# A cleared scratch tile and a wait between any two gathers of a graph kernel's second layer

### What does this kernel compute?

```python
def _tensor_product(x1, x2, weights):        # x1: (E, 128) gathered rows, x2: (E, 9) attributes
    ...
        seg = jnp.einsum('uvw,ijk,eui,evj->ewk', weights[k], _W3J[k], x1s, x2s, optimize='optimal') * _NORM[k]
        out = out.at[:, e:f].add(seg.reshape(E, mo * (2 * lo + 1)))
...
i, j = (edge_index[0], edge_index[1])        # edge_index = stack([src, dst])
summand = _tensor_product(x[i], edge_attr, [w0, w1, w2, w3, w4])
out = jax.ops.segment_sum(summand, j, num_segments=x.shape[0])
return out / float(np.sqrt(NUM_NEIGHBORS))
...
x = _layernorm(x + _L0_gnn_ref(x, src, dst, edge_weight, L0_gnn_W), axis=-1)
x = _layernorm(x + _L1_gnn_ref(x, edge_index, edge_attr_9, L1_gnn_w0, ...), axis=-1)
```

### Which lines change?

After each gather of the second layer GpSimd also clears a tile of 16 floats per partition, waits for the semaphore of that clearing, and increments a semaphore of its own, before it takes the next gather. Nothing reads the tile.

```diff
         feat = sb("feat", [P, R, D], F32)
+        spacer = sb("spacer", [P, 16], F32)
...
         pool_turn = sem("pool_turn")
+        spaced = sem("spaced")
...
                                 feat[:, t, :], None, x1,
                                 bass.IndirectOffsetOnAxis(ap=ids[t // H][:, t % H:t % H + 1], axis=0),
                             ).then_inc(feat_in[t], 16)
+                            nc.gpsimd.memset(spacer[:], 0.0).then_inc(spaced, 1)
+                            pool.wait_ge(spaced, u * R + t + 1)
+                            pool.sem_inc(pool_turn, 1)
```

### What does the profiler show before the change?

One profiled execution on the slowest core, in us unless ns is written; L12 is line 12 of the kernel. 1 busy time (PEld: TensorE's weight loads), 2 busy tenths in 40 slices (PEclk: granted clock), 3 DMA queues, 4 the chain that ended last, 5 costly groups with the idle time before them and its releaser, 6 DMA issues. The chain is left out here.

```text
span 7073.0 us, 88693 instructions
## 1 busy us (share of the span) xinstructions
PE 4241.6 (60%) x20708; PEld 3309.9 (47%) x20709; DVE 2002.9 (28%) x4415; ACT 1282.1 (18%) x3653; POOL 5185.2 (73%) x4168
## 2 busy tenths in 40 slices
PE   5555556555555555555554566666656666666665
PEld 4444444444444444444443455555545555454544
DVE  4222222222222222222222322222222222222224
ACT  2222222222222222222221200000000000000002
POOL 5888888888888888888887666666666666666664
PEclk7666666666667666666666677656776766777675
DMA  5444444444444444444444311111111111111112
GB/s 143 40 40 40 40 40 40 40 40 40 40 40 40 40 40 40 40 40 40 40 40 86 119 47 47 47 48 47 47 47 47 47 47 48 47 47 47 47 47 74
DMA packets 423294, 349.12 MB, mean 49 GB/s; under 512 B 74464, under 2 KB 369632, under 8 KB 420848
## 3 DMA queue, kind: packets, MB, share of 16 engines
q0 software_dynamic: 362560, 285.74, 29.5%
q1 hardware_dynamic: 56112, 54.84, 2.6%
q10 hardware_dynamic: 4608, 8.39, 0.3%
HBM read 189.03 MB, written 159.65 MB: 49 GB/s over the span
## 5 line engine op out<-in xcount | busy, mean ns | idle before, releaser
L640 POOL DMA_INDIRECT table<-sums,row_no x2048 | 3167.0, 1546 | 637.7 <-issue 479.0
L935 POOL DMA_INDIRECT feat<-x,ids x2048 | 1937.5, 946 | 1121.9 <-issue 587.8
L469 PE MATMUL added<-msg,same 128*128 128x130 f32 x4096 | 1002.6, 400 | 1559.4 <-ACT sums L490 857.2
L469 PEld LDWEIGHTS added<-msg,same 128*128 128x128 f32 x4096 | 791.7, 278 | 1820.9 <-ACT sums L490 993.6
L999 PE MATMUL quad<-attr_hot,feat 128*128 128x144 f32 x4096 | 996.2, 395 | 598.6 <-issue 596.0
L999 PEld LDWEIGHTS quad<-attr_hot,feat 128*128 128x128 f32 x4096 | 821.1, 271 | 862.7 <-issue 862.6
L1041 DVE TENSOR_TENSOR group<-group,quad 128x504 f32 (+1 forms) x512 | 347.1, 678 | 2190.6 <-PE quad L999 1143.8
L490 ACT COPY sums<-added 128x260 f32<-128x260 f32 x1024 | 386.1, 377 | 2806.8 <-POOLq L639 2789.6
L1006 PE MATMUL mixed<-group,mix 128*128 128x192 f32 x2304 | 638.6, 457 | 331.1 <-DVE group L1041 194.5
L537 DVE TENSOR_SCALAR away<-src_col,cst 128x8 f32 (+1 forms) x256 | 59.3, 232 | 2574.7 <-ACT sums L490 2574.7
L1006 PEld LDWEIGHTS mixed<-group,mix 128*128 128x128 f32 x2304 | 598.4, 283 | 366.0 <-DVE group L1041 213.4
(11 more groups left out here) (109 smaller groups left out, 2055.9 us busy)
## 6 DMA issues: line engine op xcount, KB each, us to landing
table<-sums,row_no POOLq DMA_INDIRECT x2048, 3.3
feat<-x,ids POOLq DMA_INDIRECT x2048
table<-acc POOLq DMA_DIRECT2D x4, 4160.0 KB, 12.4
win_x<-in_x SPq DMA_DIRECT2D x256, 64.0 KB
norm_t<-table SPq DMA_DIRECT2D x64, 256.0 KB, 4.4
attr_in<-in_edge_attr SPq DMA_DIRECT2D x129, 72.0 KB
norm_x<-in_x SPq DMA_DIRECT2D x16, 256.0 KB, 5.4
x<-norm_z ACTq DMA_DIRECT2D x16, 256.0 KB, 4.1
```

Source lines behind the costliest of these rows:

```text
L469: last = nc.tensor.matmul(added[:, j % 2, i * R_COLS:(i + 1) * R_COLS], same[h][:, t, :], msg[h][:, t, :], start=True, stop=True)
L640: pool.indirect_dma_start(tables[k], bass.IndirectOffsetOnAxis(ap=row_no[:, h * H + t:h * H + t + 1], axis=0), sums[:, h * H + t, 0:D], No ...
L935: pool.indirect_dma_start(feat[:, t, :], None, x1, bass.IndirectOffsetOnAxis(ap=ids[t // H][:, t % H:t % H + 1], axis=0),).then_inc(feat_i ...
```

### How fast was the old version?

| what | value |
|---|---|
| time, three runs | 7071.97 us median (7069.7 to 7074.34) |
| the profiled execution | 7074.86 us, span 7073.0 us |
| GpSimd busy | 5185.2 us (73%) |
| TensorE busy (weight loads, which overlap, 3309.9 us) | 4241.6 us (60%) |
| VectorE, ScalarE busy | 2002.9 us (28%), 1282.1 us (18%) |
| DMA queue of the gathers and of the first layer's scatters | 362,560 packets, 29.5% of 16 engines |

### What was predicted before the run?

TensorE bounds the second layer at 23.9 us per row until GpSimd, at 31.1 us, sets the pace: 7.2 us more per row, 128 x 7.2 = 920 us on 7072 us. Forecast 7980 us, between 7600 and 8250 us.

### What happened to the run time?

The kernel now needs 14.1% more time.

The changed kernel takes 8067.32 us (median of 8 runs, 8065.38 to 8068.46), the kernel before 7073.0 us beside it: a ratio of 1.1406, 95% interval 1.1394 to 1.1419. That is 994 us more. The profiled execution has a span of 8067.4 us, before it was 7073.0 us.

A forecast was written before the change was run, and what follows sets the result against it.

The forecast's parts named there:

- What bounds the layer: Second layer: TensorE sets the pace at 23.9 us per row; GpSimd's own work is 20 us per row.
- a gather may grow by 0.26 us for free: Second layer: GpSimd's 533.5 us of waiting, over 2048 gathers, lets each grow 0.26 us before the layer gets longer.
- What the change costs: After every second-layer gather GpSimd's pipe empties: 0.946 + 0.05 + 0.10 + 0.85 = 1.95 us per gather, 31.1 us per row.
- some 0.85 us from release to start: GpSimd's next gather, after a real wait, starts 0.78 us behind VectorE, some 0.85 us after the release.
- The strongest way to the other side: Late start belongs to TensorE's release; clearing adds at most 0.26 us; time stays 7072 us; within 0.2% given 0.07.
- The mis-sized term: GpSimd's second-layer row: 16 gathers, each at the same 1.95 us, 31.1 us per row.
- the 0.05 us allowed ahead of the clearing: Between a gather's end and its clearing up to 0.1 us may pass; 0.05 us per gather was counted.
- What was to follow: Second layer: gathered data land later, but TensorE follows within the longer row; nothing is removed in exchange.

### Why was the prediction right, and which term was off?

The forecast was 7980 us (7600 to 8250), slower; measured were 8067.32 us, beside 7073.0 us for the kernel before.

- What bounds the layer. Said: TensorE sets the pace with 23.9 us a row, GpSimd needs 20 us of that, and so a gather may grow by 0.26 us for free. On GpSimd's side that held on both sides of the limit. With one clear and wait per quad of four gathers GpSimd's waiting for others fell from 533.5 to 220.7 us while the kernel took 7113.87 us beside 7099.46 us for the kernel before on that chip; with one after every second gather GpSimd needed 26.6 us a row and the kernel took 7403.1 us. That it is TensorE itself that needs the 23.9 us is read from the trace alone: of the 598.6 us that it was idle before its quad matmuls 596.0 us were "issue", waiting for nothing that the profile shows. No run shortened TensorE's row. And not every delay of GpSimd was free (last section).
- What the change costs. Said: the clearing is about 0.10 us, and the real price is that a gather is no longer issued ahead, some 0.85 us from release to start in place of 0.30 us between gathers. Measured: a gap of 0.81 us after the clearing. This is the main cause of the outcome: the wait for the clearing empties GpSimd between any two gathers, and gathers come every 1.89 us instead of every 1.25 us. With the same clears waited for only once a row, gathers came every 1.25 us and the kernel took 7109.76 us; with every clear, wait and increment kept, and each wait satisfied by the clear before the last, they came every 1.26 us and it took 7139.91 us, both beside 7099.46 us. The clear fits into the 0.30 us gap that was there already.
- How 0.85 us was read. One event, the end of a row's first quad, released VectorE and GpSimd at once, and GpSimd's gather started 0.78 us after VectorE's addition. That was taken as the price of starting a gather from an empty pipe, whoever releases it, and it proved to be: from GpSimd's semaphore instruction to the start of the gather it is 0.77 us behind TensorE's release before the change and 0.77 us behind the clearing after it. The strongest way to the other side, that this late start belonged to TensorE's release alone, fell with that.
- The mis-sized term. The forecast put a row at 16 x 1.946 = 31.1 us, with the same cost for every gather and nothing else. The sixteen regular gathers take less, 16 x 1.885 = 30.2 us: the gap is 0.81 us for 0.85, the clearing 0.13 us for 0.10, and the 0.05 us allowed ahead of the clearing did not come (1.4 us of idle time in all). But the gap is 0.96 us at the second and fourth quad, 1.04 us at the third and 1.36 us at the row's first gather, 1.08 us a row over 0.81 us each. There GpSimd also has to take the quad's wait and increment, and at the row's start the loop's branch. The kernel before had them too, hidden while a gather ran; now they come after the clearing, and the gather starts 0.77 us after the last semaphore instruction, as everywhere. With a rare pause (below), 0.4 us a row, the sum is 31.6 us; the busy and idle time of gathers and clearings gives 31.7 us. The 0.6 us that the forecast's row was short, times 128 rows, are 77 us, most of the 87 us by which it was low (its own sum, 7072 + 920, gives 7992 us; 7980 us is 12 us less). That it came so near is partly luck: 1.0 us a row too much for the regular gathers hid part of the 1.45 us that were left out.
- What was to follow. Said: TensorE follows within the longer row. It did, waiting 1488.2 us for gathered data at the quads' matmuls where it had waited 2.2 us.

The Trainium skill, page "Perfetto Trace Analysis", section "GPSIMD Engine Instruction", advises timing GpSimd's instructions by the spacing of their starts and not by their recorded spans. The clear without its wait shows the use: it is recorded with 131 ns, and the spacing of the gathers, 1.25 us, is the same with it and without.

### What carries over to other kernels?

On GpSimd, between indirect gathers, a wait for the engine's own last instruction cost far more than that instruction, because it took away the issuing ahead: here 0.13 us of clearing cost 0.63 us per gather. Where such a wait is needed, let it ask for something one step older, with a second buffer; that alone brought the gathers back from 1.89 to 1.26 us. To price it beforehand, look for one event that releases two engines and compare when each starts, then count how often it fits into the slack (the 4.2 us a row that GpSimd waited took four waits spread over the row, not eight). The next section shows a delay that this slack did not take.

### What had not been expected

One gather in about a hundred has a far longer gap than the rest. In the timeline of the changed kernel one stands at the last gather of a row:

```profile
5523.11 0.13 POOL L941 MEMSET spacer<- 128x16 f32 x1
...
5526.44 0.95 POOL L937 DMA_INDIRECT feat<-x,ids  x1 [3.20 <-issue]
```

Twenty gaps of 3.20 us come between 4170.00 and 7852.89 us, each 2.39 us over the regular 0.81 us. Twenty of them make 48 us, 0.4 us a row. They go by gathers and not by time: each comes exactly 98 gathers after the last, 193.8 us ((7852.89 - 4170.00) / 19). With clear and wait after every second gather the gaps of 1.92 us are again 98 gathers apart, 162 us, and in the kernel whose waits ask for the clear before the last the gaps of 1.9 to 2.0 us, from 4119.45 us on, are 98 gathers or 149 us apart. What makes them was not tried.

GpSimd's wait for TensorE does not take up every such pause. In the trace before the change, gaps of 1.92 us, 1.62 us over the regular 0.30 us, stand at the second gather of three rows, 784 gathers (8 x 98) apart. Those rows took 25.0 to 25.1 us where the median is 23.8 us, though GpSimd still waited some 3.7 us for TensorE after them. In the kernel whose waits ask for the clear before the last, each pause is 1.8 us over the regular gap; outside the layer's first rows and a stretch of eight long ones it lengthened its row by 1.4 to 1.5 us at the second gather, 0.9 to 1.0 us at the fourth, 0.5 to 0.6 us at the sixth, some 0.3 us at the eighth, and 0.2 us or less from the tenth on. So a delay early in a row is not free, though four waits spread over the row were; why was not followed.
